# Graph network, message stage: source columns fetched row by row in one of four iterations instead of one of five

### What does this kernel compute?

```python
def _L1_gnn_ref(h, edge_index, bond_emb, W1, b1, W2, b2, Wa, ba):
    row, col = (edge_index[0], edge_index[1])                 # row: source, col: destination
    bond_weights = jax.nn.sigmoid(bond_emb @ Wa + ba)
    messages = jnp.concatenate([h[row], h[col], bond_emb], axis=-1)
    messages = jax.nn.relu(messages @ W1 + b1) @ W2 + b2
    messages = messages * bond_weights
    h_new = jax.ops.segment_sum(messages, row, num_segments=h.shape[0])
    return h + h_new
```

### Which lines change?

The iterations in which the fourth column is fetched row by row are 4, 8, ..., 44 in place of 5, 10, ..., 45: eleven columns for nine. SPAN, the step of that range, falls from 5 to 4, so each column's 128 rows are issued over four iterations, 32 in each, for five with 25 or 26 in each.

```diff
-        ROWED = range(5, ITS - 2, 5)
+        ROWED = range(4, ITS - 2, 4)
         LANE = G4 - 1
         SPAN = ROWED.step
         LOADED = 32
```

### What does the profiler show before the change?

One profiled execution on the slowest core, in us unless ns is written; L12 is line 12 of the kernel. 1 busy time (PEld: TensorE's weight loads), 2 busy tenths in 40 slices (PEclk: granted clock), 3 DMA queues, 4 the chain that ended last, 5 costly groups with the idle time before them and its releaser, 6 DMA issues.

```text
span 1437.4 us, 24519 instructions
## 1 busy us (share of the span) xinstructions
PE 1079.3 (75%) x6431; PEld 831.8 (58%) x6431; DVE 1173.7 (82%) x3808; ACT 776.5 (54%) x2046; POOL 1094.5 (76%) x983
## 2 busy tenths in 40 slices
PE   4788898779887845655554599888878888888864
PEld 3566676567665635654554367655656566655653
DVE  7999999999999988977878689777777777777752
ACT  4899899889898966655555233222222222222211
POOL 7777777777777736777777778888888888888885
PEclk9999989988899958878777599998999999999987
DMA  5787777877787745655554333333333333333332
GB/s 159 228 267 251 234 247 247 250 244 241 245 256 222 221 157 177 190 170 175 174 169 143 95 50 60 52 54 57 55 54 51 55 55 54 53 55 53 51 41 28
DMA packets 182820, 202.76 MB, mean 141 GB/s; under 512 B 25577, under 2 KB 135281, under 8 KB 182681
## 3 DMA queue, kind: packets, MB, share of 16 engines
q1 hardware_dynamic: 124655, 129.62, 27.8%
q0 software_dynamic: 56208, 71.03, 24.6%
q10 hardware_dynamic: 1818, 0.53, 0.2%
HBM read 90.63 MB, written 109.66 MB: 139 GB/s over the span
## 4 chain that ended last, share of the span: by engine, by line
POOL 38%; PE 21%; DVE 14%; issue 13%; DMA 9%; ACT 3%; ACTq 1%; SPq 0%; POOLq 0%; DVEq 0%
POOL out_dram L1386 12%; POOL out_dram L1487 9%; PE bank L1785 7%; POOL XE L1473 5%; DMA XE<-out_dram,gidx 4%; POOL R L185 4%; POOL O L185 3%; POOL XE L185 3%; DVE st L569 3%; PE bank L1738 2%; PE bank L1734 2%; DVE BD L607 2%; POOL XN L185 2%; PE bank L1732 2%; DVE st L574 2%
## 5 line engine op out<-in xcount | busy, mean ns | idle before, releaser
L1386 POOL DMA_INDIRECT out_dram<-BD,BS x196 | 208.4, 1063 | 86.5 <-issue 58.5
L1553 DVE TENSOR_SCALAR BD<-bank,key 128x512 f32<-128x512 f32 x192 | 143.5, 748 | 114.0 <-PE bank L1701 114.0
L1473 POOL DMA_INDIRECT XE<-out_dram,gidx x187 | 186.3, 996 | 59.3 <-issue 48.2
L1785 PEld LDWEIGHTS bank<-XN,BD 128*128 128x128 f32 x1536 | 181.2, 194 | 24.1 <-issue 22.5
L1322 PE MATMUL bank<-BD,O 128*128 128x128 f32 x392 | 106.5, 366 | 112.7 <-DVE BD L1194 94.5
L1487 POOL DMA_INDIRECT out_dram<-BS,sx x100 | 158.3, 1583 | 37.1 <-issue 32.8
L1785 PE MATMUL bank<-XN,BD 128*128 128x128 f32 x1536 | 181.6, 277 | 1.2 <-DVE XN L1598 1.2
L1487 POOL DMA_INDIRECT out_dram<-TS,sx x96 | 152.1, 1584 | 31.5 <-issue 29.0
L910 ACT ACTIVATE BD<-BD,nmr,rstd 128x128 f32<-128x128 f32 x392 | 171.3, 489 | 0.7 <-DVE nmr L590 0.7
L1322 PEld LDWEIGHTS bank<-BD,O 128*128 128x128 f32 x392 | 83.7, 264 | 122.1 <-issue 96.9
L991 PE MATMUL bank<-ident,BD 128*128 128x128 f32 x588 | 108.9, 294 | 46.0 <-DVE BD L583 28.1
(11 more groups left out here) (254 smaller groups left out, 2878.8 us busy)
## 6 DMA issues: line engine op xcount, KB each, us to landing
out_dram<-BD SPq DMA_DIRECT2D x96, 512.0 KB, 4.1
BD<-out_dram SPq DMA_DIRECT2D x1152, 0.5 KB
base_rows<-BD SPq DMA_DIRECT2D x49, 256.0 KB, 3.6
BD<-base_rows SPq DMA_DIRECT2D x49, 256.0 KB, 3.4
H<-BD SPq DMA_DIRECT2D x49, 256.0 KB, 2.8
XN<-in_x_dram SPq DMA_DIRECT2D x13, 512.0 KB, 5.4
BD<-bond_rows SPq DMA_DIRECT2D x49, 128.0 KB, 2.2
bond_rows<-in_edge_attr_dram SPq DMA_DIRECT2D x50, 125.0 KB
```

What stands on the lines that cost most here:

```text
L1386: pool.indirect_dma_start(out, bass.IndirectOffsetOnAxis(sidx[:, it * G4 + c:it * G4 + c + 1], 0), RO4[u][:, c, :], None, bounds_check=lim ...
L1473: pool.indirect_dma_start(XS4[u][:, c, :], None, halves, bass.IndirectOffsetOnAxis(gidx[:, j, 0:1], 0), bounds_check=None, oob_is_err=Fals ...
L1553: nc.vector.tensor_scalar(S4[it % 2][:, c * G4 * P:(c + 1) * G4 * P], bK[u % 2][:, :], kc, None, ALU.is_equal)
L1785: last = nc.tensor.matmul(bU[:, c * D:(c + 1) * D], hot, MS[:, b * D:(b + 1) * D], start=(b == 0 if wide else b % 2 == 0), stop=(b == G4 - ...
```

### What were the times without the change?

| | before |
| --- | --- |
| median of 3 runs | 1438.68 us |
| the profiled execution: its time, its span | 1439.12 us, 1437.4 us |
| busy in the span: PE, DVE, ACT, POOL | 75%, 82%, 54%, 76% |
| POOL L1473, gathers of source columns | x187, 186.3 us |
| POOL L1487, adding scatters | x196, 310.4 us |
| SyncE L1451, rows fetched singly | x1152 |

### What was predicted before the run?

The sync engine was to bound the kernel, at 13.2 us per iteration against GpSimd's 12.5: 42 us late, less 12 handed back, is 30, less some for catch-up, 28 us, giving 1466 us, range 1448 to 1477.

### What happened to the run time?

Run time went up by 2.5%.

The kernel after takes 1473.02 us (median of 8 runs, 1470.05 to 1476.67) against 1439.12 us of the kernel before beside it: a ratio of 1.0248, 95% interval 1.0228 to 1.0268. The profiled execution has a span of 1472.0 us where before had 1437.4, 34.6 us more. It was forecast at 1466 us, range 1448 to 1477.

A forecast was written before the change was run, and what follows sets the result against it.

The forecast's parts named there:

- GpSimd paces the stage before: Message stage before: GpSimd's four adding scatters and four gathers take 12.8 us per iteration, 11.5 where sync fetches the fourth column.
- The sync engine's rows are not free: Sync engine's queue: 0.32 us per row, about 2.4 per register load; 53.0 us per column after, 13.2 per iteration.
- The transpose of iteration 44 near 1391 us: TensorE, last fetched column: rows out only near 1391 us, so its transpose, at 1348.58 before, comes 42 us late.
- 12 us are handed back: GpSimd waits with gathers already made ahead; an estimated 12 us in hand shrinks the 42 us delay to about 30.
- 2 more by a quicker catch-up: End of the kernel: a discount for quicker catch-up, taking the delay from about 30 us to 28 us.
- The two gathers fewer: GpSimd's message stage: two more columns taken from it are worth 2 x 1.3 = 2.6 us, if nothing else moves.
- The strongest way to the other side: Sync queue: early rows or overlapped register loads hide the backlog; only GpSimd's 2.6 us show, 1436 us; no separate chance given.

### Why was the prediction right, and where its sum was off?

The main cause, shown: with 32 rows an iteration the sync engine needs 13.2 us and GpSimd 12.4, so the rows of the source columns come later with every iteration, and the kernel is 34.6 us longer in the profiles (1472.0 for 1437.4). With the change in place and 96 of 128 rows fetched the time was 1436.6 us; with all 128 row DMAs but one register load in place of 44 (so that the same 32 rows are fetched again and again) it was 1436.1; with the columns left as they were and only 32 more row DMAs and one more register load for each it was 1472.3. In GpSimd's own rows the loss is idle time, mostly before the adding scatters, whose sums come late: 35.5 us more of it in all, and 0.9 us less of busy time.

**GpSimd paces the stage before, at 12.8 us for an iteration of eight indirect DMAs, 11.5 where it has seven.** Right. A cycle of five took 62.2 us by the timeline before, 12.4 each.

**The sync engine's rows are not free: 0.32 us for a row, about 2.4 us around a register load, 53.0 us for a column and its four bond loads.** Right. After, the four iterations took 52.8 us: 32 rows in 10.2 to 10.7 us, a register load of 2.1 us in the trace, 2.2 with what surrounds it, and 0.4 us for the bond load. How much reserve the engine had is in the waits of its queue before, up to its last row at 1334.9 us (from 860 to 1335 us: who waited for whom, us in total, times, longest):

```profile
SPq L1462 <- PE bank L1704: 45.8, 22, 4.7
```

In this stretch it waited for TensorE's bond transposes, which gate it, and for nothing else: 45.8 us. Asked for were 256 more rows at 0.32 us and eight more loads at 2.1 us: 82 + 17 = 99 us. The difference, 53 us, and 1.5 us of a later start are nearly the 56 us by which the last row went out later (1391.0 for 1334.9). Before, the last column's rows were out 25 us ahead of their transpose (1360.4); after, 1 us ahead of it (1392.0).

The Trainium skill, "DMA: Bandwidth & Descriptors", section "Rules for kernel authors", says that spreading DMAs over several issuing engines brings no bandwidth and only saves sequencer issue time. This case's trace agrees on the half that it can show: the issue time was the scarce thing, 0.32 us for a row of 512 bytes, with the DMA engines busy for a third (0.33 from 917 to 970 us). Issuing part of the rows from another engine was not tried.

**The transpose of iteration 44 near 1391 us.** Right: 1392.0 us.

**12 us are handed back between that transpose and the sums GpSimd waits for, and 2 more by a quicker catch-up; the end moves by 28 us.** This is the step whose size was off; its mechanism held. Against the kernel before, the transpose of iteration 44 was 43.5 us late, that of iteration 46 33.8, the end 34.6. So 8.9 us came back and not 14: 9.7 between the two transposes, less 0.8 in the tail. The 12 us were an estimate that no row carried, and the further 2 us were a discount without a row. The sum with the measured term, 42 - 9 = 33 us, would have given 1472 us against 1473.0 measured. Against the run with 96 rows, which has the same pattern of gathers and no late rows, the lag falls from 49.5 us at iteration 44 (1392.0 for 1342.6) to 38.5 at iteration 46 (1414.1 for 1375.6) and is 38.5 at the end (1472.0 for 1433.5): 11 us come back while GpSimd's stock of gathers lasts, and nothing after; at iteration 46 TensorE waits for a gather again, 0.96 us.

A part of what does not come back is TensorE's clock, as far as the trace can tell. In the iteration behind each long wait it is slower. Over the stretch from 1000 to 1100 us the granted clock was 0.88 after and 0.94 before. One cycle of four iterations after, in columns of time, time busy and counts of each engine (TensorE, its weight loads, VectorE, ScalarE, GpSimd), and then granted clock, DMA share and GB/s:

```profile
917.00:970.00 53.00, 41.27 (x254) 30.78 (x255) 37.05 (x120) 12.92 (x28) 39.56 (x32) 0.89 0.33 51
```

In each such cycle TensorE stands for 11 to 13 us and then does one transpose in 0.47 us where it is 0.27 elsewhere. Mostly that costs nothing, since the next wait for rows absorbs it. Behind the last wait, at 1392.0, no such wait follows. There the granted clock was 0.50, the lower of its two levels (1.2 GHz), while TensorE stood, 0.53 in the first 4 us of work, and then 1.00 (2.4 GHz):

```profile
1387.00:1392.00 5.00, 0.00 (x0) 0.00 (x0) 0.00 (x0) 0.00 (x0) 4.15 (x3) 0.50 0.25 41
1392.00:1396.00 4.00, 3.96 (x12) 2.32 (x13) 2.59 (x7) 1.26 (x3) 3.28 (x3) 0.53 0.65 131
1396.00:1403.00 7.00, 7.00 (x47) 5.42 (x48) 5.53 (x20) 1.46 (x3) 2.78 (x3) 1.00 0.22 41
```

The next iteration's transposes began 11.2 us after that of the fourth column at 1392.0, where it takes about 9.4 undisturbed (9.7 from iteration to iteration, less 0.3 for the three columns before it): 1.8 us. The chain that ended last runs through this stretch to GpSimd, which stood for 4.3 us until 1403.7 and then made no pause over 0.3 us until 1445.5, so the 1.8 us probably reach the end. No run took the clock's part away by itself.

**The two gathers fewer are worth 2.6 us if nothing else moves.** The runs fit it and do not show it apart. It does not show in the kernel after, where GpSimd has time to spare; there the gathers took 3.4 us less than before and the adding scatters 2.5 us more. With all register loads but one taken away the kernel took 1436.1 us for 1438.0, a ratio of 0.9978 (0.9963 to 0.9993); 2.6 us would be 0.9982. With 96 rows the interval, 0.9976 to 1.0009, holds both no gain and this one.

**The strongest way to the other side: the rows run early enough, or the register loads overlap the issues.** Neither. Each of the eleven fetched columns was waited for, the first for 8.3 us already, and the register loads stand in series with the issues, since taking them away shortens an iteration from 13.2 to 11.0 us. That the small DMAs themselves are too many falls with the same run: all 1408 went out, 32 in an iteration, and the loss was gone. A narrower spread as such costs nothing: with nine columns whose rows go out over four iterations instead of five, and none in the fifth, the kernel took 1438.8 us for 1438.2. And the effect is a threshold, not a share: with 120 of 128 rows, 6% fewer, the kernel took 1448.1 us for 1473.0, and with 96 1436.6.

### What carries over to other kernels?

Work that is moved from a pacing engine to one that looks idle has to be priced per cycle on the one that receives it, issues, register loads and all, and held against the pacing engine's cycle; the reserve is the receiver's waits in the old trace up to the last piece of that work, here 46 us where 99 were asked for. Below that threshold the gain is at most the pacer's, forecast at 2.6 us here; above it each iteration adds its excess, and 0.8 us over some 40 iterations undid it more than tenfold. A backlog is handed back only as far as the stock of work done ahead reaches, which is to be read from the last dependent transposes and not guessed.

### What did the runs show of the hardware that was not expected?

- A second register copy before each row DMA on the sync engine is far from free: it made 32 rows take 12.6 us instead of 10.2 to 10.7, about 0.07 us for each copy, and with that the kernel with one register load was as slow as the kernel with 44 (1477.4 us for 1473.0).
- The load of 32 registers took 2.04 to 2.24 us after (median 2.11, 44 of them), in series with the issues. The Trainium skill, "DMA: Bandwidth & Descriptors", section "Latency and other measured facts", gives a floor of about 600 ns for such a load; the loads here are 3.5 times that, for 32 registers each. In the same trace the sync engine's load of a single value (L222) took 0.475 us, somewhat below that floor.
- The row issues went out at nearly one speed in every run without the second copy: 0.32 to 0.33 us for a row, at 24, 26, 30 or 32 in an iteration, from scattered addresses or from the same 32.
